# Causal attention: the mask of the diagonal block on VectorE in place of a bf16 product on TensorE

### What does this kernel compute?

```python
att = jnp.einsum('bhqd,bhkd->bhqk', q, k) * scale
causal = jnp.tril(jnp.ones((T, T), dtype=bool))
att = jnp.where(causal, att, jnp.finfo(att.dtype).min)
att = jax.nn.softmax(att, axis=-1)
y = jnp.einsum('bhqk,bhkd->bhqd', att, v)
```

### Which lines change?

The product that adds the mask is left out, and the last product of the scores signals VectorE in its place. VectorE adds the mask tile to the last block of the row, in place in PSUM, and waits on a semaphore of its own for that before it takes the maximum.

```diff
-                            t.matmul(into, qk[0][:, h, qi * P:qi * P + P], qk[1][:, h, some],
-                                     start=True, stop=(keys > lo + 512), skip_group_check=True)
-                        t.matmul(out[:, qi * P:keys], k.identb[:], k.causal[:], start=False, stop=True,
-                                 skip_group_check=True).then_inc(s_ready, 1)
+                            mm = t.matmul(into, qk[0][:, h, qi * P:qi * P + P], qk[1][:, h, some], start=True, stop=True)
+                        mm.then_inc(s_ready, 1)
...
                     def largest(n):
                         dve.wait_ge(s_ready, b * STEPS + n + 1)
+                        own = sc(n)[:, n // HEADS * P:]
+                        v.tensor_tensor(own, own, k.causal[:], ALU.add).then_inc(masked, 1)
+                        dve.wait_ge(masked, b * STEPS + n + 1)
                         v.tensor_reduce(neg_max[:, n:n + 1], sc(n), AX.X, ALU.max, negate=True).then_inc(max_ready, 1)
```

More of the change, by code:

```diff
@@ L1837, in attention3 @@
         weights = Splitting(k, "f_weights", k.split_last, [sb(f"f_stage{i}", [P, 512]) for i in range(2)])
-        names = ("q_loaded", "k_loaded", "late_loaded", "k_copied", "stored", "proj_ready", "hi_taken", "proj_taken", "v_ready", "v_taken", "s_ready", "max_ready", "prob_ready",
+        names = ("q_loaded", "k_loaded", "late_loaded", "k_copied", "stored", "proj_ready", "hi_taken", "proj_taken", "v_ready", "v_taken", "s_ready", "masked", "max_ready", "prob_ready",
                  "t_ready4", "t_ready5", "t_taken4", "t_taken5", "o_ready", "wide_ready", "i_ready", "i_taken", "y_taken",
                  "z_ready", "added")
-        (q_loaded, k_loaded, late_loaded, k_copied, stored, proj_ready, hi_taken, proj_taken, v_ready, v_taken, s_ready, max_ready, prob_ready, t_ready4, t_ready5, t_taken4, t_taken5,
+        (q_loaded, k_loaded, late_loaded, k_copied, stored, proj_ready, hi_taken, proj_taken, v_ready, v_taken, s_ready, masked, max_ready, prob_ready, t_ready4, t_ready5, t_taken4, t_taken5,
          o_ready, wide_ready, i_ready, i_taken, y_taken, z_ready, added) = (k.sem("f_" + n) for n in names)
```

### What does the profiler show before the change?

How to read it: one execution, slowest core, us unless ns; L and a number is a source line. 1 busy time by engine, 2 the same in 40 slices (tenths; PEclk the granted TensorE clock), 3 DMA queues, 4 the chain that set the end, 5 groups by cost and what they waited for, 6 DMA issues and landing times. The chain is left out here.

```text
span 1168.6 us, 20869 instructions
## 1 busy us (share of the span) xinstructions
PE 923.2 (79%) x6536; PEld 724.4 (62%) x6538; DVE 754.0 (65%) x1910; ACT 600.0 (51%) x1416; POOL 297.9 (25%) x300
## 2 busy tenths in 40 slices
PE   3499999865464879999951486898989677999998
PEld 3377877753353867888740254656566455777775
DVE  3456766686666844444338464686768755988987
ACT  0044344344423044454435464676758566888885
POOL 1497200042100767777743022000000000000000
PEclk8799999978576579999985698999999778999999
DMA  9704200000002011111133466353530007455430
GB/s 384 287 7 140 73 0 1 1 1 0 1 1 73 0 39 53 49 52 52 50 94 82 103 161 172 73 144 72 144 73 1 1 8 142 90 115 109 92 81 18
DMA packets 48548, 88.70 MB, mean 76 GB/s; under 512 B 6083, under 2 KB 19923, under 8 KB 47209
## 3 DMA queue, kind: packets, MB, share of 16 engines
q1 hardware_dynamic: 43880, 78.52, 25.5%
q0 software_dynamic: 4608, 9.45, 3.0%
HBM read 70.51 MB, written 17.43 MB: 75 GB/s over the span
## 5 line engine op out<-in xcount | busy, mean ns | idle before, releaser
L2142 ACT ACTIVATE f_prob<-psum,f_neg_max 128x128 f32<-128x128 f32 (+7 forms) x128 | 95.3, 745 | 34.8 <-DVE f_neg_max L2078 33.6
L2078 DVE TENSOR_REDUCE f_neg_max<-psum 128x1 f32<-128x128 f32 (+7 forms) x128 | 95.9, 751 | 22.6 <-PE psum L1987 21.9
L2001 PE MATMUL psum<-ident,f_prob 128*128 128x128 f32 x576 | 88.4, 281 | 21.0 <-DVE f_probT L2084 15.4
L1714 ACT ACTIVATE e_hid<-psum,f_b 128x512 f32<-128x512 f32 x128 | 87.7, 690 | 32.0 <-PE psum L90 30.1
L1786 DVE TENSOR_TENSOR e_weighted_lo<-e_weighted,e_weighted_hi 128x512 fp32r<-128x512 f32 x128 | 88.5, 692 | 23.9 <-ACT e_weighted_hi L1720 18.0
L1003 PE MATMUL psum<-ident,y 128*128 128x128 f32 x128 | 33.4, 411 | 84.7 <-ACT y L963 84.0
L1782 DVE TENSOR_TENSOR e_weighted<-e_hid,e_gate_all 128x512 f32<-128x512 f32 x128 | 87.6, 685 | 11.7 <-DMA e_gate_all<-gate_rows 11.7
L1514 DVE TENSOR_TENSOR e_hid<-e_gate,psum 128x342 f32<-128x342 f32 x72 | 36.8, 511 | 80.1 <-ACT e_gate L1468 78.4
L1720 ACT CAST e_weighted_hi<-e_weighted 128x512 fp32r<-128x512 f32 x128 | 78.4, 613 | 9.3 <-DVE e_weighted L1782 9.3
L1003 PEld LDWEIGHTS psum<-ident,y 128*128 128x128 f32 x128 | 21.8, 206 | 96.3 <-ACT y L963 95.7
L2001 PEld LDWEIGHTS psum<-ident,f_prob 128*128 128x128 f32 x576 | 62.9, 142 | 28.0 <-DVE f_probT L2084 17.9
(11 more groups left out here) (387 smaller groups left out, 2424.8 us busy)
## 6 DMA issues: line engine op xcount, KB each, us to landing
e_gate_all<-gate_rows SPq DMA_DIRECT2D x16, 1024.0 KB, 11.6
conv_xs<-in_x_rows SPq DMA_DIRECT2D x8, 1152.0 KB, 20.1
qk_parts<-y SPq DMA_DIRECT2D x32, 256.0 KB, 4.2
f_q<-qk_parts SPq DMA_DIRECT2D x32, 256.0 KB, 4.7
f_k<-qk_parts SPq DMA_DIRECT2D x20, 256.0 KB, 6.7
conv_taps<-in_taps SPq DMA_DIRECT2D x8, 512.0 KB, 20.6
y<-qk_parts SPq DMA_DIRECT2D x12, 256.0 KB, 4.8
b_stage<-in_w SPq DMA_DIRECT2D x4, 684.0 KB, 4.0
```

Source lines behind the costliest of these rows:

```text
L1714: s.activation(hid[n % HID][:], ps[:, n % 4], ACT.Gelu, bias=k.f1_b[:, n:n + 1]).then_inc(hid_taken, 1)
L2001: mm = t.transpose(TR[:, place(n, kb)], prob[n % 4][:, kb * P:kb * P + P], k.ident[:])
L2078: v.tensor_reduce(neg_max[:, n:n + 1], sc(n), AX.X, ALU.max, negate=True).then_inc(max_ready, 1)
L2142: s.activation(prob[n % 4][:, 0:(n // HEADS + 1) * P], sc(n), ACT.Exp, bias=neg_max[:, n:n + 1], accum_out=total[:, n:n + 1]).then_inc(pro ...
```

### How long did it take before?

| | |
|---|---|
| measured time | 1171.51 us (1169.06 to 1171.9) |
| the profiled execution's own time | 1170.33 us |
| its span | 1168.6 us |
| first and last mask product | 674.4 and 908.8 us |
| busy in the span: PE, DVE, ACT | 923.2, 754.0, 600.0 us |

### Did it help?

Run time went up by 2.1%.

The changed kernel takes 1195.41 us (1193.56 to 1196.11, 4 runs) against 1170.28 us (1168.83 to 1171.9, 4 runs) before: the ratio is 1.0212, with a 95% interval of 1.0191 to 1.0233. It is slower by 25 us; the forecast was about 6 us, and the time lies above its range.

What follows compares the result with a forecast made beforehand. It took TensorE to lead the attention narrowly and VectorE to lead after the change (about 56 us per batch against 46.2). Three to four times 1.8 us, about 6 us more, gave 1177.5 us, range 1166 to 1189.

Steps and rivals of the forecast that it cites:

- a batch grow by 1.8 us: Attention, per batch: about 2.8 us lost in sixteen wide steps, 1 us gained in sixteen narrow ones.
- TensorE led by little: Attention before the change: over one batch of 60 us TensorE is busy for 53.7 us, VectorE for 44.4.
- VectorE had room in the narrow steps: Sixteen narrow steps: VectorE waits for the mask product, TensorE leads; some of its 3.7 us returns, 1 us gained per batch.
- the wide steps lose 2.8 us per batch: Sixteen wide steps: with the additions VectorE needs 33.8 us where the stretch takes 31, about 2.8 us more per batch.
- the 0.36 counted: Time in us counted for each of VectorE's 128 additions, 46 us in all; nearest profiled row 0.379 us.
- the first batch hides its share: First batch: TensorE's 15.0 us wait hides what happens in front of it, so three to four batches count.
- TensorE's wait of 15.0 us for a load of queries: First batch: TensorE waits 15.0 us for this load, which was to hide what happens in front of it.
- the place in the chain: Attention, rival after the result: the addition costs because it stands between scores and maximum; no chance given.

### Why was the prediction wrong?

**The main cause.** VectorE had hardly any time left in the attention in which it could do more, in the narrow tiles neither, and the change gave it 128 additions of 0.301 us, 38.6 us in all. Only some 12.9 us of them found room, by an estimate from the waits that VectorE had anyway: those for TensorE's scores fell from 21.9 to 12.4 us and those for ScalarE from 23.3 to 19.9. With an addition of the same size and TensorE's mask product kept, the kernel took 1194.64 us; with neither, 1169.74 us, against 1169.92 us before. So the addition costs the whole 25 us and the product it replaces was worth nothing that can be measured. The forecast had a batch grow by 1.8 us, 1 us less in its narrow half and 2.8 more in its wide one; the second batch grew by 7.6. So of the 5.8 us missed, 4.7 lie in the narrow half.

**That TensorE led by little: this failed.** It was read from busy times, 53.7 of 60 us against VectorE's 44.4. With 7.5 us of products out of a batch and nothing put in their place, TensorE was still shown busy for 52.1 of 60 us, and the second batch took 59.7 us where it had taken 60.1. The Trainium skill (Perfetto Trace Analysis, Identifying the Most-Contended Engine) says that the busy share of matmuls is a poor measure of how close the engine is to its limit, and points instead to the share of its peak work that is done and to the busy share of weight loads; this case agrees, since the weight loads are busy for 37.4 of the 60 us, less than VectorE. VectorE's own 74% is a mean that holds the end of each batch, where it is idle. Two stretches of the kernel before, a tile of 256 keys and one of 768 (length, then busy and count of PE, PEld, DVE, ACT, POOL, then granted clock):

```profile
751.10:753.60 2.50, 2.24 (x17) 1.65 (x17) 2.42 (x9) 2.48 (x12) 0.00 (x0) 1.00 0.00 0
771.00:779.40 8.40, 7.53 (x72) 4.96 (x71) 6.74 (x12) 6.02 (x15) 0.00 (x0) 1.00 0.77 187
```

At 256 keys VectorE was busy for 2.42 of 2.50 us and ScalarE for 2.48: these two left no room. At 768 keys VectorE was busy for 80%; what became of the rest is told below.

**That VectorE had room in the narrow steps, for a gain of 1 us per batch: this failed most.** They lost 3.7 us in the second batch. VectorE's wait of 21.9 us for the mask product was real but hardly lay where an addition could use it. The maxima of the kernel before, by the width of their row (busy, mean ns, idle before them):

```profile
L2078 DVE TENSOR_REDUCE f_neg_max<-psum 128x1 f32<-128x384 f32 x16 | 8.8, 553 | 0.2
...
L2078 DVE TENSOR_REDUCE f_neg_max<-psum 128x1 f32<-128x256 f32 x16 | 6.7, 419 | 0.0
...
L2078 DVE TENSOR_REDUCE f_neg_max<-psum 128x1 f32<-128x128 f32 x16 | 4.3, 286 | 10.2 <-PE psum L1987 10.2
```

Almost half of it, 10.2 us, stands before the tiles of 128 keys, with which a batch begins, and 5.3 of that is one wait, before the very first step, which lasted 5.4 us after the change; at 256 and 384 keys there was none.

**That the wide steps lose 2.8 us per batch: right in its direction, too small.** They lost 3.9 us in the second batch. In the last batch, from whose 31 us the 2.8 was read, they lost 2.6 us, but that is luck in part: with the 0.301 us that an addition took in place of the 0.36 counted, the same sum gives 1.8. The additions were set against the gaps of VectorE there, and only some of these gaps were filled; the other batches have one more kind, which cannot be. The tile of 768 keys in the kernel before:

```profile
773.51 0.69 DVE L2069 SCALAR_TENSOR_TENSOR y<-psum,y 128x512 fp32r<-128x512 f32 x1 [1.09 <-ACT y L2132]
...
775.59 0.88 PE L2001 MATMUL psum<-ident,f_prob 128*128 128x128 f32 x6 [0.87 <-DVE f_probT L2084]
```

and in the kernel after:

```profile
779.88 0.69 DVE L2067 SCALAR_TENSOR_TENSOR y<-psum,y 128x512 fp32r<-128x512 f32 x1 [1.08 <-ACT y L2133]
...
780.49 0.29 DVE L2077 TENSOR_TENSOR psum<-psum,causal 128x128 f32<-128x128 f32 x1
780.81 0.96 DVE L2079 TENSOR_REDUCE f_neg_max<-psum 128x1 f32<-128x768 f32 x1
781.68 0.55 DVE L2085 COPY f_probT<-psum 128x384 f32<-128x384 f32 x1
...
782.28 0.87 PE L1999 MATMUL psum<-ident,f_prob 128*128 128x128 f32 x6 [1.60 <-DVE f_probT L2085]
```

VectorE's gap is a wait in its own list, 1.09 us for ScalarE's part of the next batch's projection; it is there after the change as before, and the addition comes on top of it. There are twelve such waits, 23.3 us in all before and 19.9 after; without the longest one, of 10.8 and 7.2 us in the first batch, they come to 12.5 and 12.7. TensorE's next transposes need the copy at the end of that list. They waited 0.87 us for it before and wait 1.60 us now: in this tile the time of the dropped product goes there, and the addition's too.

**That the first batch hides its share: right by luck, through another wait.** TensorE's wait of 15.0 us for a load of queries, which was named for it, ends before the first step and hides nothing. What hid part of the additions is VectorE's 10.8 us behind a store, in the middle of that batch, which shrank to 7.2 us; the batch grew by 2.3 us only.

**Whether the place in the chain or the time on VectorE counts.** Operations of the same size that nobody needs, placed ahead of the wait for the scores, brought the kernel to 1196.92 us; some 5 to 7 us of that are a few of them held up by GpSimd, and the other 20 to 22 us are near the change's 25. So the time on VectorE is most of it. The converse also holds in part: with 112 maxima each 0.13 us shorter, since they leave out 128 columns, 15 us in all, the kernel took 1166.02 us against 1170.71, so that relief pays about a third. Which engine stands next behind VectorE in each tile was not tried by itself, nor what the semaphore between addition and maximum costs, about 0.03 us each time.

### What carries over to other kernels?

Before work is moved from one engine to another, ask of each tile of the stage, without the stage's ends, which engine's copy or result the others wait for; a busy share over the whole stage, TensorE's above all, does not tell it. The idle time of an engine that runs its list in order is room only where the new work can stand in it: a wait that stays in front of the next item is no room. When engines are closely matched, as here, work added to the leader costs much of its length (25 of 38.6 us), while relief of a follower may give nothing (29.8 us of products gave none) and relief of the leader only a part (4.7 of 15 us).

### What did the hardware show that was not expected?

In the kernel with operations that nobody needs, a VectorE addition with both inputs in SBUF took 1.91 us instead of 0.281 when it began 0.13 us after a GpSimd cast of 128x2048 floats, and ended 0.14 us after that cast did (807.17 + 1.91 against 807.04 + 1.90 us). The same came at the end of each batch but the last, 1.89 to 1.92 us. The change's own additions, with one input in PSUM, met the same cast at the same three places and took 0.29 us inside it:

```profile
804.11 1.90 POOL L1950 CAST f_k<-y 128x2048 fp32r<-128x2048 f32 x1 [65.82 <-PE psum L1985]
...
804.38 0.29 DVE L2077 TENSOR_TENSOR psum<-psum,causal 128x128 f32<-128x128 f32 x1
```

The Trainium skill (SBUF — State Buffer, Who interferes with whom) says that a VectorE instruction with two SBUF inputs contends with a GpSimd instruction that reads SBUF, and that the one that comes second waits for the other's end; the trace agrees.

The granted clock was 0.50 of full speed, the lower level of 1.2 GHz, from 754.8 to 758.2 us of the changed kernel, in the tile of 256 keys; in the same tile before it was 1.00. TensorE had been busy for 3.80 of the 6.8 us ahead of the fall. The missing products are not needed for it: with product and addition both in the kernel the clock of that tile was 0.57. It is not the cause of the loss either: with the useless operations of the other run the same tile had a clock of 1.00 in the third batch and took 3.64 us, against 3.67 in the changed kernel. Where VectorE was given nothing to add, the low clock did show: with neither product nor addition the tiles of 128 and 256 keys took 6.0 us in the second batch at 1.00, and 6.7 us in the third, with 0.50 from 810.5 to 813.9 us.
